# Own scans of a state space layer: four scans of 256 columns per state, or two of 514 with the initial values in front columns

### Which function is being tuned?

```python
delta = jax.nn.softplus(dt_lr @ W_dt.T + dt_bias)
A = -jnp.exp(A_log)
dA = jnp.exp(jnp.einsum('bld,dn->lbdn', delta, A))
dBu = jnp.einsum('bld,bln,bld->lbdn', delta, Bp, u)
def step(h, inp):
    dA_t, dBu_t = inp
    h = dA_t * h + dBu_t
    return (h, h)
_, hs = jax.lax.scan(step, h0, (dA, dBu))
y = jnp.einsum('lbdn,bln->bld', hs, Cp)
y = y + D_skip * u
y = y * _silu(gate)
return y @ W_out.T
```

### Which lines change?

The tiles dA, dBu and h get a front column in each block, so that a block has 257 columns. The front column of dA is set to zero once; the front column of dBu gets the initial value of the state, by a copy from PSUM for each state in place of one for each group; the tile h0 is gone. A scan runs over two blocks at once, 2 x 257 = 514 columns, and the zero in front of the second block drops what the first carries. The products with the gated C in the last three states cover two blocks each, and what counted single blocks counts halves. The diff leaves out the moved addresses and the list of semaphores.

```diff
...
         W = at("weighted", [P, WB, 2, DI], W_AT)
         Hs = at("sums", [P, DI], HS_AT)
-        h0 = at("h0", [P, NS, DB], H0_AT)
-        dA = at("dA", [P, OB, DB, CH], DA_AT)
-        dBu = at("dBu", [P, OB, DB, CH], DBU_AT)
-        h = at("h", [P, HB, DB, CH], H_AT)
+        dA = at("dA", [P, OB, DB, 1 + CH], DA_AT)
+        dBu = at("dBu", [P, OB, DB, 1 + CH], DBU_AT)
+        h = at("h", [P, HB, DB, 1 + CH], H_AT)
         hC = at("hC", [P, DB, CH], HC_AT)
...
 
         SCANS_AT = [19 + PAIRS * n for n in range(LAST[0])]
+        CUTS_OF = [((0, 2), (2, 4))] * LAST[0] + [((0, 2), (2, 4))] * len(LAST)
+        SCANS_TO = [0]
+        for n in range(NS):
+            SCANS_TO.append(SCANS_TO[n] + len(CUTS_OF[n]))
+
         EXPS = DB + DB * SPANS * NS
...
 
                     if n >= OB:
-                        act.wait_ge(s["scan_done"], DB * (n - OB + 1))
+                        act.wait_ge(s["scan_done"], SCANS_TO[n - OB + 1])
+                    if n < OB:
+                        act.wait_ge(s["start_set"], 1)
                     for d in range(DB):
-                        act.activation(dA[:, n % OB, d, :], ssm["delta"][:, d, :], ACT.Exp,
+                        act.activation(dA[:, n % OB, d, 1:], ssm["delta"][:, d, :], ACT.Exp,
                                        scale=A[:, d, n:n + 1]).then_inc(s["step_done"], 1)
...
 
                     if n >= OB:
-                        pool.wait_ge(s["scan_done"], DB * (n - OB + 1))
+                        pool.wait_ge(s["scan_done"], SCANS_TO[n - OB + 1])
                     pool.wait_ge(b_ld[n // GWIDE % 2], 16 * (n // GWIDE // 2 + 1))
-                    pool.tensor_tensor(dBu[:, n % OB], ssm["du"][:], spread(Bb, n), ALU.mult).then_inc(
+                    pool.tensor_tensor(dBu[:, n % OB, :, 1:], ssm["du"][:], spread(Bb, n), ALU.mult).then_inc(
                         s["dbu_done"], 1)
...
                     pool.wait_ge(s["y_done"], n + 1)
                     for ds in (slice(0, DB // 2), slice(DB // 2, DB)):
-                        pool.wait_ge(s["scan_done"], DB * n + ds.stop)
-                        pool.tensor_tensor(hC[:, ds], h[:, n % HB, ds], spread(Cb, n)[:, ds], ALU.mult).then_inc(
+                        pool.wait_ge(s["scan_done"], SCANS_TO[n] + min(len(CUTS_OF[n]), ds.stop // 2))
+                        pool.tensor_tensor(hC[:, ds], h[:, n % HB, ds, 1:], spread(Cb, n)[:, ds], ALU.mult).then_inc(
                             s["hc_done"], 1)
...
                     pe.wait_ge(s["group_out"], g + 1)
                     if g:
-                        pe.wait_ge(s["h0_done"], g)
+                        pe.wait_ge(s["h0_done"], GWIDE * g)
                     lo, k = GROUPS[g][0], len(GROUPS[g])
...
                 for i, n in enumerate(LAST):
                     for k in range(DB):
-                        pe.wait_ge(s["prod_done"], DB * i + k + 1)
-                        out_part(hC if i == 0 else h[:, n % HB], k, stop=(n == NS - 1 and k == DB - 1))
+                        pe.wait_ge(s["prod_done"], 2 * i + k // 2 + 1)
+                        out_part(hC if i == 0 else h[:, n % HB, :, 1:], k, stop=(n == NS - 1 and k == DB - 1))
                 for t in range(V_GAP[0]):
...
             def _(dve):
                 dve.memset(sum_ps[:], 0.0).then_inc(s["sum_zero"], 1)
+                dve.memset(dA[:, :, :, 0:1], 0.0).then_inc(s["start_set"], 1)
 
...
                     lo, hi = GROUPS[g][0], GROUPS[g][-1] + 1
                     dve.wait_ge(s["h0_in"], g + 1)
-                    dve.tensor_copy(h0[:, lo:hi, :], h0_ps[:, lo:hi, :]).then_inc(s["h0_done"], 1)
-
-                def own_scan(n, d):
-                    dve.wait_ge(s["step_done"], DB * n + d + 1)
-                    if d == 0:
+                    for n in range(lo, hi):
+                        if n >= OB:
+                            dve.wait_ge(s["scan_done"], SCANS_TO[n - OB + 1])
+                        dve.tensor_copy(dBu[:, n % OB, :, 0], h0_ps[:, n, :]).then_inc(s["h0_done"], 1)
+
+                def own_scan(n, i):
+                    lo, hi = CUTS_OF[n][i]
+                    flat = lambda t: t[:, lo:hi].rearrange("p d c -> p (d c)")
+                    dve.wait_ge(s["step_done"], DB * n + hi)
+                    if i == 0:
                         dve.wait_ge(s["dbu_done"], n + 1)
-                        dve.wait_ge(s["h0_done"], GROUP_OF[n] + 1)
+                        dve.wait_ge(s["h0_done"], n + 1)
                         if n >= HB:
                             dve.wait_ge(s["hc_done"], 2 * (min(n - HB, LAST[0] - 1) + 1))
-                    dve.tensor_tensor_scan(h[:, n % HB, d, :], dA[:, n % OB, d, :], dBu[:, n % OB, d, :],
-                                           h0[:, n, d:d + 1], ALU.mult, ALU.add).then_inc(s["scan_done"], 1)
-
-                def gated(i, d):
-
-                    n = LAST[i]
-                    dve.wait_ge(s["scan_done"], DB * n + d + 1)
+                    dve.tensor_tensor_scan(flat(h[:, n % HB]), flat(dA[:, n % OB]), flat(dBu[:, n % OB]),
+                                           dA[:, n % OB, lo, 0:1], ALU.mult, ALU.add).then_inc(s["scan_done"], 1)
+
+                def gated(i, k):
+
+                    n, ds = LAST[i], slice(2 * k, 2 * k + 2)
+                    dve.wait_ge(s["scan_done"], SCANS_TO[n] + k + 1)
                     dve.wait_ge(s["c_gated"], i + 1)
                     if i == 0:
                         dve.wait_ge(s["y_done"], LAST[0] + 1)
-                    out = hC[:, d, :] if i == 0 else h[:, n % HB, d, :]
-                    dve.tensor_tensor(out, h[:, n % HB, d, :], Cg[i][:, d, :], ALU.mult).then_inc(s["prod_done"], 1)
+                    out = hC[:, ds] if i == 0 else h[:, n % HB, ds, 1:]
+                    dve.tensor_tensor(out, h[:, n % HB, ds, 1:], Cg[i][:, ds], ALU.mult).then_inc(s["prod_done"], 1)
 
...
                             state_out(g)
                     for n, first in enumerate(SCANS_AT):
-                        if p == first:
-                            own_scan(n, 0)
-                            own_scan(n, 1)
-                        if p == first + 2:
-                            own_scan(n, 2)
-                            own_scan(n, 3)
-                for d in range(DB):
-                    own_scan(LAST[0], d)
-                for d in range(DB):
-                    gated(0, d)
+                        if p in (first, first + 2) and (p - first) // 2 < len(CUTS_OF[n]):
+                            own_scan(n, (p - first) // 2)
+                for k in range(2):
+                    own_scan(LAST[0], k)
+                for k in range(2):
+                    gated(0, k)
                 state_out(len(GROUPS) - 1)
                 for i in (1, 2):
-                    for d in range(DB):
-                        own_scan(LAST[i], d)
-                        gated(i, d)
+                    for k in range(2):
+                        own_scan(LAST[i], k)
+                        gated(i, k)
 
...
```

More of the change, by code:

```diff
@@ L690 @@
 E_AT, W_AT, HS_AT, H0_AT, DA_AT = 120064, 163072, 179456, 181504, 181760
-DBU_AT, H_AT, HC_AT, B_AT, C_AT, PLACE_AT, SMALL_AT = 194048, 206336, 214528, 218624, 222720, 226816, 226848
+DBU_AT, H_AT, HC_AT, B_AT, C_AT, PLACE_AT, SMALL_AT = 194112, 206464, 214688, 218784, 222880, 226976, 227008
 OWN_BASE, S_AT, DUT_AT, BM_AT, CTX_AT = 40160, 60896, 89600, 118272, 27328
@@ L848, in middle @@
         names = ("exp_done", "tiled_done", "mult_done", "summed", "group_out", "h0_in", "h0_done",
-                 "step_done", "dbu_done", "scan_done", "hc_done", "y_done", "sum_zero", "place_loaded",
+                 "step_done", "start_set", "dbu_done", "scan_done", "hc_done", "y_done", "sum_zero", "place_loaded",
                  "y_gated", "c_rows", "c_step", "c_gated", "prod_done", "proj_done", "x1T_in", "x1T_done", "q_in", "q1_done", "qrest_done",
```

### What did one profiled run look like?

The page is one execution under the profiler, slowest core; times in us unless marked ns, Lnnn a source line. Parts: engine busy times, 40 slices in busy tenths (PEclk is TensorE's granted clock), DMA queues, the critical chain, the costliest instruction groups (busy, mean ns, idle before and its releaser), DMA issues.

```text
span 469.6 us, 7036 instructions; the slowest of 8 cores (462.0 to 469.6 us)
## 1 busy us (share of the span) xinstructions
PE 402.7 (86%) x2681; PEld 244.4 (52%) x2681; DVE 374.1 (80%) x463; ACT 313.5 (67%) x470; POOL 128.4 (27%) x91
## 2 busy tenths in 40 slices
PE   2999977618699999999999999999877888998975
PEld 2554323207576655665656665678523444444554
DVE  0899779999468899999999999996498887862523
ACT  0576897566998979696969696811312566677723
POOL 0001000000094166666666666630000044000000
PEclk9999999855789999999999999999975999999979
DMA  7485302024050001010101100696405946000000
GB/s 189 120 207 166 83 0 67 1 67 76 21 126 2 1 1 46 1 45 2 46 15 34 38 8 1 164 136 113 101 0 77 132 97 164 1 2 1 1 3 22
DMA packets 19584, 27.90 MB, mean 59 GB/s; under 512 B 7093, under 2 KB 14085, under 8 KB 19142
## 3 DMA queue, kind: packets, MB, share of 16 engines
q1 hardware_dynamic: 16782, 22.79, 22.3%
q0 software_dynamic: 1136, 3.58, 3.2%
q10 hardware_dynamic: 1632, 1.06, 0.8%
HBM read 23.28 MB, written 4.12 MB: 58 GB/s over the span
## 4 chain that ended last, share of the span: by engine, by line
PE 37%; DVE 19%; issue 9%; ACT 4%; POOL 2%; DMA 1%; SPq 0%; DVEq 0%; POOLq 0%; ACTq 0%
DVE weighted L1427 8%; PE tiled_ps L1158 8%; PE sum_ps L1174 6%; PE pv_ps L1276 5%; DVE half L1460 4%; DVE h L1442 4%; PE exp_ps L1245 4%; PE max_ps L1221 4%; PE out_ps L1193 3%; ACT PT L1060 1%; PE h_ps L1186 1%; PE gate_ps L1404 1%; ACT decay L1008 1%; PE v_ps L1206 1%; ACT decay L1018 1%
## 5 line engine op out<-in xcount | busy, mean ns | idle before, releaser
L1427 DVE TENSOR_TENSOR weighted<-tiled_ps,duT 128x1024 f32<-128x1024 f32 x112 | 130.2, 1211 | 12.9 <-PE tiled_ps L1158 12.8
L1158 PEld LDWEIGHTS tiled_ps<-ident,decay 128*128 128x128 f32 x896 | 99.4, 143 | 54.1 <-ACT decay L1018 36.8
L1158 PE MATMUL tiled_ps<-ident,decay 128*128 128x128 f32 x896 | 115.3, 280 | 5.2 <-ACT decay L1008 4.8
L1018 ACT ACTIVATE decay<-S,A 128x896 f32<-128x896 f32 x124 | 118.1, 1034 | 0.0
L1060 ACT ACTIVATE PT<-exp_ps 128x512 f32<-128x512 f32 (+1 forms) x104 | 55.4, 600 | 39.2 <-PE exp_ps L1245 39.0
L1460 DVE TENSOR_REDUCE half<-max_ps 128x1 f32<-128x802 f32 x64 | 60.1, 986 | 17.4 <-PE max_ps L1221 17.1
L1174 PE MATMUL sum_ps<-weighted,Bm 128*2 128x512 f32 x448 | 58.3, 592 | 6.4 <-DVE weighted L1427 6.4
L1100 POOL TENSOR_TENSOR hC<-h,C_spread 128x512 f32<-128x512 f32 x26 | 33.3, 1281 | 63.7 <-DVE h L1442 63.7
L1442 DVE TENSOR_TENSOR_SCAN h<-dA,h,dBu 128x256 f32<-128x256 f32 x64 | 48.9, 801 | 1.6 <-DVE h L1433 1.4
L1221 PE MATMUL max_ps<-Kg,Qg 99*128 99x401 bf16 x128 | 36.2, 374 | 9.6 <-DVE half L1460 5.4
L1091 POOL TENSOR_TENSOR dBu<-du_own,B_spread 128x1024 f32<-128x1024 f32 x16 | 38.3, 2396 | 0.8 <-DMA B_spread<-scratch_bcd 0.8
(11 more groups left out here) (190 smaller groups left out, 515.0 us busy)
## 6 DMA issues: line engine op xcount, KB each, us to landing
Kg<-scratch_kd SPq DMA_DIRECT2D x24, 200.1 KB
scratch_kd<-kpart SPq DMA_DIRECT2D x6, 384.0 KB, 4.9
B_spread<-scratch_bcd SPq DMA_DIRECT2D x8, 256.0 KB, 3.6
xT<-in_xT_before SPq DMA_DIRECT2D x4, 451.0 KB, 9.0
C_spread<-scratch_bcd SPq DMA_DIRECT2D x7, 256.0 KB, 3.4
mask_first<-in_mask SPq DMA_DIRECT2D x1, 1601.0 KB, 14.4
ctx<-in_ctxT SPq DMA_DIRECT2D x3, 512.0 KB, 8.6
w_in<-in_WinT SPq DMA_DIRECT2D x2, 512.0 KB, 10.1
```

Source lines behind the costliest of these rows:

```text
L1018: act.activation(E[:, q % EB, d, :], S[:, d, p * SW:(p + 1) * SW], ACT.Exp, scale=A[:, d, n:n + 1]).then_inc(s["exp_done"], 1)
L1158: mm = pe.transpose(tiled[p % TB][:, j, d * P:(d + 1) * P], E[:, (SPANS * n + b * SPANS // NB) % EB, d, at:at + P], keep["ident"][:])
L1427: dve.tensor_tensor(W[:, p % WB], tiled[p % TB][:], duT[:, 2 * i:2 * i + 2, :], ALU.mult).then_inc(s["mult_done"], 1)
```

### What were the times without the change?

| | before |
|---|---|
| time, median of 3 runs (lowest, highest) | 472.39 us (471.66, 473.01) |
| time of the profiled execution | 471.66 us |
| span of its slowest core (all cores 462.0 to 469.6 us) | 469.6 us |
| TensorE busy | 402.7 us (86%) |
| VectorE busy | 374.1 us (80%), 463 instructions |
| ScalarE busy | 313.5 us (67%) |
| GpSimd busy | 128.4 us (27%) |
| weighings on VectorE, L1427 | 112, 130.2 us busy |
| own scans on VectorE, L1442 | 64, 48.9 us busy |

### Faster or slower?

Change in run time: -0.68%.

The kernel took 468.68 us (median of 5 runs, 468.34 to 470.0) against 472.39 us before. The ratio is 0.9932 with a 95% interval of 0.9911 to 0.9953: faster by 3.7 us by the medians and by 3.2 us by the ratio, whose interval is 2.2 to 4.2 us.

A forecast was written before the change was run, and what follows sets the result against it. VectorE's weighings and own scans, alternating with TensorE, bound the 130 us affected; 0.19 + 0.12 + 0.19 = 0.5 us a period, over six periods and a half one 3.4 us. Likeliest 469.1 us, 8 in 10 between 467.3 and 471.5.

The forecast's parts named there:

- The price of a joined scan of 514 columns: Scans in the loop: 1.95 ns a column and about 0.2 us per instruction, so 514 columns cost about 1.20 us.
- The price of the pair that it replaces: Scans in the loop: a pair of 256 columns takes 1.39 us, so a joined scan takes 0.19 us less.
- The first place lies where TensorE sets the pace, so it gives nothing: First scan pair of a period, at 205.14: TensorE sets the pace there, gain nothing; the other three are on the path.
- The third place: Scan pair at 215.63, which took 1.83 us: seems held up by something else, counted at 0.12 us a period.
- The half period behind the six whole ones: End of the loop: the half period with its two scans counts beside six periods of 0.5 us, 3.4 us in all.
- The second copy of the initial values: Per group: fits into the 0.20 us the first scan already waits on the first copy; TensorE paces there, about 0.
- The last three states: VectorE saves more than a microsecond, but TensorE is chained through the output products for 13.06 us, so nothing comes of it.
- The way to a slower kernel: Joined scan as long as the pair, second copy's 0.35 us wait exposed in seven groups: 2.5 us, 474.9 us; slower 0.06.

### Why the total came out as predicted, though its parts did not

The main cause of the 3.7 us is shown: two blocks in one scan save the fixed part of one instruction, 0.11 us, at each of four places in a period of the loop, and all four are on the path. A period is the time for two states, 22.36 us before; a place is where two blocks are scanned between two weighings. With every block scanned by itself and all else kept as in the kernel after, the period went from 21.83 back to 22.27 us, and the kernel to 471.36 us. The rest of the 0.53 us a period is not the joining. The new placing of the buffers (the scans' results in rows of 257 columns, and buffers moved by up to 160 bytes) let GpSimd's product with C run in 1,188 ns in place of 1,281, and the kernel before with that placing alone came down from 22.36 to 22.24 us; 0.03 us of this went to the front columns and the second copy. Over the six whole periods the change makes 3.2 us, and the half period behind them, which ends in GpSimd's chain, gives 0.3 more.

The prediction of 469.1 us against the measured 468.68 us stands on a sum of 0.5 us a period where 0.53 was measured. That the two are so near is luck: it counted the four scan places at 0, 0.19, 0.12 and 0.19 us, and they saved 0.10, 0.10, 0.23 and 0.10. Each was off by about 0.1 us, two each way.

- The price of a joined scan of 514 columns, 1.20 us, worked out from a scan of 448 columns in the stage before: right. From its start to the next weighing it holds VectorE for 1.20 us. The split behind it was not: it put about 0.2 us on each instruction and 1.95 ns on a column, where the runs show 0.11 us and, as an estimate from (1.20 - 0.11) / 514, 2.1 ns. The step from 448 to 514 columns is so short that this did not show.
- The price of the pair that it replaces: wrong, and the term of the sum that was mis-sized. The prediction took 1.39 us, the length of the two scans' records in the profile, while it had priced the joined scan by the busy time of 16 scans in a row, where overlaps count once. The record of the last instruction runs on for 0.09 us under the next one; from start to start the pair held VectorE for 1.30 us. A place saves 0.10 us, not 0.19.
- "The first place lies where TensorE sets the pace, so it gives nothing": this step failed. With that one place scanned by block again the period grew by 0.11 us, from 21.83 to 21.94. The chain of waits had named TensorE's sum because it ended at 207.51, 0.05 us before a weighing at 207.56. But that weighing was the second of two that ran without a gap (206.45 to the scan at 208.69, 2.24 us, the same as from 205.46 to 207.70 after the change): VectorE had only just come free. It was a tie, and VectorE had no wait there. Its one wait for TensorE in a period, 0.48 us, comes before the first scan place and is as long in both kernels.
- The third place, whose length of 1.83 us the prediction put down to something it did not name, counted at 0.12 us: too small, it saved 0.23. The scan there makes little way until GpSimd has made dBu: the next weighing begins 1.11 us after GpSimd's end before and 1.00 after. The place thus ends GpSimd's chain from the scan before it, and what the new placing took from that chain, 0.12 us, came on top of the shorter scan. The prediction had no term for GpSimd.
- The half period behind the six whole ones, counted with both of its scans at 0.19 us each to make 3.4 us in all: near the measured 0.34 us, but not by the prediction's own rule, as the first of these scans is again a first place, which it held to give nothing. The two scans gave 0.10 us each. The rest came from GpSimd, over which the path runs there to the output products: from its second product with C to the first of these took 8.48 us before and 8.35 after.
- The second copy of the initial values costs nothing: right. From the start of the first copy to the scan it is 0.36 us in both kernels (204.78 to 205.14; 203.89 to 204.25). Between the kernel before with only the new placing and the kernel after with each block scanned by itself, 0.03 us a period is left for it and for the front columns together.
- The last three states give nothing: right. The output products on TensorE stayed at 13.06 us on the chain, though VectorE ended its part there earlier.
- The way to a slower kernel, a joined scan as long as the pair and an exposed second copy: neither came about, with 1.20 against 1.30 us and with the 0.36 us unchanged.

### What carries over to other kernels?

Price an instruction that is to be replaced by the distance between starts, and price its replacement in the same way; the length of a record mixes in what overlaps the next instruction. Where a chain of waits changes engines within a few hundredths of a microsecond, look whether the waiting engine had any gap at all before counting the work behind it as free. In a periodic loop, compare the period: it told 0.1 us apart here, where the whole kernel's time has an interval of 2 us.

### What did the runs show of the hardware that was not expected?

- The fixed part of a scan on VectorE is 0.11 us for an instruction: eight scans of 257 columns in a period against four of 514 differ by 0.44 us. The Trainium skill, "Vector Engine (DVE) Microarchitecture Reference", section "Measured stream behaviour on trn2", states about 75 ns an instruction for built-in operations with one and two sources. The 0.11 us measured for the scan is more, and it decides here.
- A product of 128 x 512 float32 elements on GpSimd took 1,281 ns with its input in rows of 256 columns, and 1,188 ns when the rows were 257 columns apart and read from the second. Whether the spacing of the rows or the moved buffers make the difference was not told apart.
- The front columns, which start rows at an odd word, cost the scans nothing that shows: pairs of 257 columns at offset rows took 1.30 to 1.31 us from their start to the next weighing, as pairs of 256 did.
- A scan that begins while GpSimd works on SBUF gets little done until GpSimd ends, however early it began: with 0.53, 0.65 and 1.69 us of overlap, the time from GpSimd's end to the next instruction was each time 0.2 us less than the unhindered scans take.
